# First stage and scan stage in one block, with the first batch's step sizes stored and fetched first

**Trace summary.** How to read it: one execution, slowest core, us unless ns; L and a number is a source line. 1 busy time by engine, 2 the same in 40 slices (tenths; PEclk the granted TensorE clock), 3 DMA queues, 4 the chain that set the end, 5 groups by cost and what they waited for, 6 DMA issues and landing times. The chain is left out here.

```text
span 596.3 us, 8031 instructions
## 1 busy us (share of the span) xinstructions
PE 529.3 (89%) x2728; PEld 237.8 (40%) x2728; DVE 458.3 (77%) x657; ACT 332.1 (56%) x489; POOL 310.3 (52%) x336
## 2 busy tenths in 40 slices
PE   2999227999999999999999998987998999999995
PEld 1533002333333333333333322454555666666553
DVE  6385728599999999999999994863667886877731
ACT  2536829456476665766476601450126776767773
POOL 2000006499979897999979896254762121112110
PEclk9899658699999999999999998997999999999999
DMA  8220591234352534444432211979324443425200
GB/s 265 107 74 22 195 347 67 80 142 159 123 189 73 176 128 141 158 132 153 148 135 88 78 47 39 204 186 160 142 96 98 83 83 62 84 59 87 43 22 18
DMA packets 49514, 69.92 MB, mean 117 GB/s; under 512 B 5195, under 2 KB 26723, under 8 KB 49091
## 3 DMA queue, kind: packets, MB, share of 16 engines
q1 hardware_dynamic: 49315, 69.33, 41.1%
q0 software_dynamic: 160, 0.10, 0.1%
HBM read 57.09 MB, written 11.93 MB: 116 GB/s over the span
## 5 line engine op out<-in xcount | busy, mean ns | idle before, releaser
L776 POOL TENSOR_TENSOR hC<-h,c_rep 128x1024 f32<-128x1024 f32 x64 | 151.0, 2360 | 107.6 <-DVE h L759 105.2
L759 DVE TENSOR_TENSOR_SCAN h<-dA,bank 128x1024 f32<-128x1024 f32 x64 | 146.3, 2286 | 2.1
L1480 DVE TENSOR_REDUCE rowmax<-bank 128x1 f32<-128x384 f32 (+3 forms) x176 | 104.8, 637 | 31.8 <-PE bank L1113 31.4
L675 ACT ACTIVATE dA<-delta_rep,A 128x512 f32<-128x512 f32 (+1 forms) x128 | 81.7, 710 | 29.4 <-DVE h L759 29.2
L782 POOL TENSOR_TENSOR weighted<-hidden,w_rep 128x512 f32<-128x512 f32 x64 | 81.2, 1269 | 9.9 <-PE bank L610 9.0
L749 DVE TENSOR_TENSOR bank<-du_rep,bank 128x1024 f32<-128x1024 f32 x64 | 78.1, 1221 | 3.5 <-issue 2.0
L1345 ACT ACTIVATE probs<-bank 128x896 f32<-128x896 f32 x64 | 59.0, 921 | 35.0 <-PE bank L1156 33.9
L685 ACT ACTIVATE silu_g<-bank 128x512 f32<-128x512 f32 x68 | 38.9, 596 | 68.5 <-PE bank L588 68.3
L588 PE MATMUL bank<-xnP,gate_g 128*128 128x512 f32 x128 | 71.4, 644 | 5.5 <-ACT silu_g L685 5.5
L597 PE MATMUL bank<-xnP,gate_v 128*128 128x512 f32 x128 | 68.8, 619 | 2.2 <-DVE hidden L737 1.7
L610 PE MATMUL bank<-weighted,down 128*128 128x512 f32 x128 | 68.5, 618 | 0.0
(11 more groups left out here) (172 smaller groups left out, 742.5 us busy)
## 6 DMA issues: line engine op xcount, KB each, us to landing
w_rep<-comb_dram SPq DMA_DIRECT2D x64, 256.0 KB, 3.1
delta_rep<-delta_dram SPq DMA_DIRECT2D x32, 256.0 KB, 4.0
du_rep<-du_dram SPq DMA_DIRECT2D x32, 256.0 KB, 3.5
c_rep<-c_dram SPq DMA_DIRECT2D x16, 256.0 KB, 3.3
q_rows<-q_stack SPq DMA_DIRECT2D x16, 192.0 KB, 3.4
k_rows<-k_stack SPq DMA_DIRECT2D x16, 192.0 KB, 4.3
q_free<-q_stack SPq DMA_DIRECT2D x16, 192.0 KB, 4.9
delta_dram<-delta SPq DMA_DIRECT2D x3, 512.0 KB, 5.7
```

Of the source, the lines that this page charges most:

```text
L675: ins = nc.scalar.activation(dA[:, n % A_SLOTS, g, g:], delta_rep[:, r % REP_SLOTS, g, g:], ACT.Exp, scale=scale)
L759: nc.vector.tensor_tensor_scan(row(h[:, n % 2]), row(dA[:, n % A_SLOTS]), row(bank[:, DBU:DBU + 2, :]), 0.0, ALU.mult, ALU.add).then_inc(s ...
L776: nc.gpsimd.tensor_tensor(hC[:, n % C_SLOTS], h[:, n % 2], c_rep[:, q, :].unsqueeze(1).to_broadcast([P, 2, SEQ]), ALU.mult).then_inc(hC_do ...
L1480: nc.vector.reduce_max(rowmax[:, t % 2, i, heads[0]:heads[-1] + 1], src, AX_X).then_inc(max_done, 1)
```

**Old kernel.**

| what | value |
|---|---|
| median of 3 runs | 597.53 us (594.71 to 598.78) |
| the profiled execution: its time, its span | 598.05 us, 596.3 us |
| PE busy | 529.3 us (89%) |
| VectorE (DVE) busy | 458.3 us (77%) |
| ScalarE (ACT) busy | 332.1 us (56%) |
| GpSimd (POOL) busy | 310.3 us (52%) |
| 64 scans on DVE (L759) | 146.3 us, 2286 ns each |
| 64 `hC` products on POOL (L776) | 151.0 us, 2360 ns each |

**Reference program.**

```python
xr = x @ W_in
xi, res = jnp.split(xr, 2, axis=-1)
...
u = jax.nn.silu(xc.transpose(0, 2, 1))
dbc = u @ W_x
...
delta = jax.nn.softplus(delta_r @ W_dt + b_dt)
A = -jnp.exp(A_log)
deltaA = jnp.exp(delta[..., None] * A)
dBu = delta[..., None] * Bm[:, :, None, :] * u[..., None]

def step(h, inp):
    dA_t, dBu_t, C_t = inp
    h = dA_t * h + dBu_t
    y_t = jnp.einsum('bdn,bn->bd', h, C_t)
    return (h, y_t)
...
y = ys.transpose(1, 0, 2) + u * D
y = y * jax.nn.silu(res)
return y @ W_out
```

**Modification.** Both functions now fill one block, and the barrier between them is gone; what it guarded is guarded by semaphores. The tiles of `prepare` lie in tiles of `mix` (`hC`, `dA`, `silu_g`, `h`, `ffn_rows` and others), and one PSUM tensor serves all stages, with other bank numbers in `mix`. Batch 0's exponential, logarithm, `finish` and store come ahead of the last batches' work, and its rows are fetched before the routing weights. At the start of `mix`, ScalarE makes two decays, four silus and then two decays, where it made four decays and then four silus. Renamed semaphores and further aliased tiles are left out of the diff.

```diff
+A_SLOTS, C_SLOTS, G_SLOTS = 6, 4, 5
...
+    shares = T["ffn_rows"][:].rearrange("p k t -> p (k t)")
+    xn = shares.rearrange("p (n c) -> p n c", c=P)
+    small_rows = T["h"][:].rearrange("p a k t -> p (a k t)")
+    gate_w, gate_bias, iota = (small_rows[:, k * EXPERTS:(k + 1) * EXPERTS] for k in range(3))
+    routing = T["silu_g"]
+    by_tile = lambda t, e: t.rearrange("p (n e) -> p n e", e=e)
+    scores, biased = by_tile(routing[:, 0, :], EXPERTS), by_tile(routing[:, 1, :], EXPERTS)
+    hit = routing[:, 2:4, :].rearrange("p k (n e) -> p k n e", e=EXPERTS)
+    top_val, top_f = by_tile(shares[:, 0:8 * TILES], 8), by_tile(shares[:, 8 * TILES:16 * TILES], 8)
...
+    W_in = T["dA"][:, A_SLOTS - 2, 0, :]
+    taps = T["dA"][:, A_SLOTS - 2, 1, :].rearrange("p (k c) -> p k c", c=P)
+    W_tap = T["dA"][:, A_SLOTS - 1, 0, :].rearrange("p (k c) -> p k c", c=P)
...
-    early_du = sb("du", [P, BATCH - 1, HALVES, SEQ])
-    early_delta = sb("delta", [P, BATCH - 1, HALVES, SEQ])
-    delta = [early_delta[:, b] for b in range(BATCH - 1)] + [T["last_delta"][:]]
-    du = [early_du[:, b] for b in range(BATCH - 1)] + [T["last_du"][:]]
+    conv = T["dA"][:, A_SLOTS - 1, 1, :]
+    comb = routing[:, 4, :].rearrange("p (n b e) -> p n b e", n=TPB, b=BATCH)
+    combT = T["hidden_shared"]
+    delta = [T["hC"][:, 0], T["hC"][:, 2], T["delta_rep"][:, REP_SLOTS - 1], T["last_delta"][:]]
+    du = [T["hC"][:, 1], T["hC"][:, 3], T["du_rep"][:, REP_SLOTS - 1], T["last_du"][:]]
...
@@ -172,27 +172,21 @@
         for q in range(QUADS):
             load_c(sp, T, 0, q)
         store_c(1)
+        store_scan(0)
+        sp.wait_ge(delta_out[0], 16)
+        sp.wait_ge(du_out[0], 16)
+        for r in range(2):
+            load_rows(sp, T, r, "delta")
+            load_rows(sp, T, r, "du")
         store_c(2)
         sp.wait_ge(comb_ready, 1)
         sp.dma_start(T["comb_dram"], combT[:]).then_inc(comb_out, 16)
         sp.wait_ge(comb_out, 16)
         for n in range(W_SLOTS):
             load_weights(sp, T, n)
-        store_scan(0)
-        sp.wait_ge(delta_out[0], 16)
-        sp.wait_ge(du_out[0], 16)
-        for r in range(2):
-            load_rows(sp, T, r, "delta")
-            load_rows(sp, T, r, "du")
-        for b in range(1, BATCH - 1):
+        store_c(BATCH - 1)
+        for b in range(1, BATCH):
             store_scan(b)
-        store_c(BATCH - 1)
-        store_scan(BATCH - 1)
-        sp.wait_ge(T["experts_in"], 16 * len(T["expert_loads"]))
-        sp.wait_ge(c_out[1], 16 * (BATCH - 1))
-        for b in range(1, BATCH - 1):
-            sp.wait_ge(delta_out[b], 16)
-            sp.wait_ge(du_out[b], 16)
 
     @block.gpsimd
     def _(pool):
@@ -261,26 +254,27 @@
         nc.scalar.activation(scores[:].rearrange("p a b -> p (a b)"), logits, ACT.Sigmoid).then_inc(scores_ready, 1)
         gates(1)
         low_rank(0)
-        for b in range(2, BATCH):
-            gates(b)
-            absolute(b - 2)
-            low_rank(b - 1)
-        L = BATCH - 1
+        gates(2)
+        absolute(0)
+        low_rank(1)
+        exponential(0)
+        act.wait_ge(small_in, 16 * n_small)
+        nc.scalar.activation(A[:], A[:], ACT.Exp).then_inc(a_ready, 1)
+        logarithm(0)
+        gates(3)
+        absolute(1)
+        low_rank(2)
         act.wait_ge(comb_turned, 1)
         nc.scalar.copy(combT[:], bank[:, COMB, :]).then_inc(comb_ready, 1)
-        for b in range(L - 1):
-            exponential(b)
-        absolute(L - 1)
-        exponential(L - 1)
-        low_rank(L)
-        act.wait_ge(small_in, 16 * n_small)
-        nc.scalar.activation(A[:], A[:], ACT.Exp).then_inc(a_ready, 1)
-        for b in range(L):
-            logarithm(b)
-        absolute(L)
-        exponential(L)
-        logarithm(L)
-        act.wait_ge(comb_ready, 1)
+        exponential(1)
+        absolute(2)
+        low_rank(3)
+        exponential(2)
+        logarithm(1)
+        logarithm(2)
+        absolute(3)
+        exponential(3)
+        logarithm(3)
 
     @block.vector
     def _(dve):
@@ -366,6 +360,14 @@
         convolve(2)
         positive(0)
 
+        def finish(b):
+            dve.wait_ge(zpos_done, b + 1)
+            dve.wait_ge(softlog_ready, b + 1)
+            nc.vector.tensor_tensor(delta[b], zpos[b], delta[b], ALU.add).then_inc(delta_ready, 1)
+            dve.wait_ge(delta_ready, b + 1)
+            dve.wait_ge(u_ready, b + 1)
+            nc.vector.tensor_tensor(du[b], delta[b], u[:, b], ALU.mult).then_inc(du_ready, 1)
+
         nc.vector.tensor_tensor(scores[:], scores[:], hit[:, 0], ALU.mult).then_inc(route, 1)
         dve.wait_ge(route, step + 1)
         nc.vector.reduce_sum(wsum[:], scores[:], AX_X).then_inc(route, 1)
@@ -376,26 +378,16 @@
         nc.vector.tensor_tensor(comb[:].rearrange("p n b e -> p b n e"), by_batch(scores[:]),
                                 by_batch(winv[:].unsqueeze(2).to_broadcast([P, TILES, EXPERTS])),
                                 ALU.mult).then_inc(comb_done, 1)
-        for b in range(3, BATCH):
-            convolve(b)
-        def finish(b):
-            dve.wait_ge(softlog_ready, b + 1)
-            nc.vector.tensor_tensor(delta[b], zpos[b], delta[b], ALU.add).then_inc(delta_ready, 1)
-            dve.wait_ge(delta_ready, b + 1)
-            dve.wait_ge(u_ready, b + 1)
-            nc.vector.tensor_tensor(du[b], delta[b], u[:, b], ALU.mult).then_inc(du_ready, 1)
-
-        for b in range(1, BATCH - 1):
-            positive(b)
-        dve.wait_ge(zpos_done, BATCH - 1)
-        for b in range(BATCH - 1):
-            finish(b)
+        convolve(3)
+        finish(0)
+        positive(1)
         dve.wait_ge(a_ready, 1)
         nc.vector.tensor_scalar(A[:], A[:], -1.0, None, ALU.mult).then_inc(a_neg, 1)
-        positive(BATCH - 1)
-        dve.wait_ge(zpos_done, BATCH)
-        finish(BATCH - 1)
-        dve.wait_ge(a_neg, 1)
+        positive(2)
+        finish(1)
+        positive(3)
+        finish(2)
+        finish(3)
 
     @block.tensor
     def _(pe):
@@ mix @@
-    bank = ctx.enter_context(nc.psum_tensor("bank1", [P, 8, 512], F32))
-    DBU, SUM, B_BANK, V_BANK, O_BANK, G_BANK = 0, 2, 3, 4, 5, 6
+    bank = T["bank"]
+    DBU, G_BANK, B_BANK, SUM, V_BANK, O_BANK = 0, 2, 4, 5, 6, 7
...
+    dA, hC, silu_g, hidden_shared = T["dA"], T["hC"], T["silu_g"], T["hidden_shared"]
+    h = T["h"]
+    hidden, weighted = T["ffn_rows"][:, 0:2], T["ffn_rows"][:, 2:4]
...
-    block = ctx.enter_context(nc.Block())
+    block = T["block"]
...
@@ -542,9 +529,14 @@
                 sp.wait_ge(dBu_done, last_period(r - REP_SLOTS) + 1)
                 load_rows(sp, T, r, "du")
 
+        for b in range(1, BATCH - 1):
+            sp.wait_ge(T["delta_out"][b], 16)
+            sp.wait_ge(T["du_out"][b], 16)
         load_rows(sp, T, 2, "delta")
         load_rows(sp, T, 2, "du")
         for n in range(1, NN):
+            if n == N // 2:
+                sp.wait_ge(T["c_out"][1], 16 * (BATCH - 1))
             if n == N:
                 sp.wait_ge(T["delta_out"][BATCH - 1], 16)
                 sp.wait_ge(T["du_out"][BATCH - 1], 16)
@@ -575,6 +567,8 @@
                 return
             if n > 0:
                 pe.wait_ge(dBu_done, n)
+            else:
+                pe.wait_ge(T["comb_ready"], 1)
             nc.tensor.matmul(bank[:, B_BANK, :], T["sel_b"][:, n % 8 // 2, :], low[0:STATES, n // N, :], start=True,
                              stop=True).then_inc(B_ready, 1)
 
@@ -584,6 +578,8 @@
             b, i = x // M, x % M
             if x >= 2:
                 pe.wait_ge(silu_ready, x - 1)
+            elif x == 0:
+                pe.wait_ge(T["sres_ready"], BATCH)
             w = T["gate_g"][:, i, :] if i < SHARED else T["shared_gate"][:, P:2 * P]
             nc.tensor.matmul(bank[:, G_BANK + x % 2, :], w, xs(b), start=True, stop=True).then_inc(g_ready, 1)
 
@@ -593,6 +589,8 @@
             b, i = x // M, x % M
             if x > 0:
                 pe.wait_ge(hidden_done, x)
+            else:
+                pe.wait_ge(T["zpos_done"], BATCH)
             w = T["gate_v"][:, i, :] if i < SHARED else T["shared_gate"][:, 0:P]
             nc.tensor.matmul(bank[:, V_BANK, :], w, xs(b), start=True, stop=True).then_inc(v_ready, 1)
 
@@ -616,6 +614,8 @@
             if q == 0:
                 if x > 0:
                     pe.wait_ge(y_kept, x)
+                else:
+                    pe.wait_ge(T["skip_ready"], HALVES)
                 nc.tensor.matmul(bank[:, SUM, :], T["skip_diag"][:, x % 2, :], u[:, x // 2, x % 2, :], start=True,
                                  stop=False)
             pe.wait_ge(hC_done, 2 * m + 2)
@@ -692,10 +692,13 @@
             act.wait_ge(down_done, M * (b + 1))
             nc.scalar.copy(xnP[:, b, PAD:], bank[:, O_BANK, :]).then_inc(out_kept, 1)
 
-        for n in range(4):
+        act.wait_ge(T["a_neg"], 1)
+        for n in range(2):
             decay(n)
         for x in range(4):
             silu(x)
```

(55 more changed lines are left out.)

**Estimate beforehand.** VectorE's chain was taken to pace the scan, about 4.2 us a period. First product 12 us earlier plus first hidden row 2.5 us gives 14.5 us, less 1 to 2 us for half clock: 584.5 us, range 577 to 591.

**Effect.** The edit saved 1.4% of the run time.

The change made the kernel faster. The median after is 589.29 us (586.0 to 590.88, 4 runs) against 596.93 us before; the ratio is 0.9862, with a 95% interval of 0.9813 to 0.9912. In a later set of runs the same two kernels took 585.81 and 594.57 us, ratio 0.9833 (0.9766 to 0.99). So the change is worth 7.6 to 8.8 us in these two sets.

A forecast was written before the change was run, and what follows sets the result against it.

The forecast's parts named there:

- That engines stood still at the boundary, and that removing it starts the scan 12 us earlier: Between first stage and scan: VectorE, waiting from 76.2 to 87.96 us, would be free near 75.5 us; first product 12 us earlier.
- That the extra work on ScalarE would be absorbed: Before the last gates: some 6 us added on ScalarE, 3.69 us of it formerly idle; last logarithm still ends near 73 us.
- That the first hidden row comes another 2.5 us earlier and that this reaches the end: Scan start: only two decays precede the silus, so the first hidden row gains another 2.5 us; earlier scan means earlier end.
- That 1 to 2 us be taken off for a longer stall at half clock: Early scan: six decays between two groups of silus leave TensorE idle longer at half clock, taking 1 to 2 us off.
- The feared other side: Before the second silus: TensorE, idle longer, stays at half clock some 20 us more, costing over 15 us; about 600 us.

**Why the prediction was right in its mechanism and too large in its sum.**

**The main cause.** The kernel became 7.6 to 8.8 us faster because VectorE no longer stands at the block boundary between the first stage and the scan. Its products and scans set the pace of the scan stage (in the kernel after it is busy for 9.9 of 10 us from 110 us on). From its last product of the first stage to its first product of the scan it lost 11.8 and 12.6 us in two traces of before and less than 0.1 us in two of after, so that the scan begins at 75.89 and 75.69 us instead of 87.96 and 89.55. With the block boundary and its waits put back into the new kernel, 7.1 us were lost there again, the first product fell back to 82.22 us and the kernel took 590.61 us. With only the old orders put back in one block it began at 76.77 us, ScalarE waited for its rows and the first hidden row for its silu, and the kernel took 589.34 us. With both parts new it took 585.81 us, with before at 594.57. So the orders without the boundary's removal give 4.0 us, its removal without the orders 5.2 us, and both 8.8 us, close to the sum of 9.2. Each of these gains is uncertain by about 2 us or more, as before itself spreads (the interval of the first runs from 2.6 to 7.3 us). A kernel with both parts put back was not run, so a small effect of the new PSUM banks and shared tiles is not excluded.

**That engines stood still at the boundary, and that removing it starts the scan 12 us earlier: right.** The forecast was VectorE free near 75.5 us; it began the first product at 75.89 us. Before, the boundary held it from 76.2 us on for two reasons that the change took away together: stores, of batches 1 and 2 among them, that were issued only behind the fetched rows, from 75.59 us on, and the barrier that waited for them. With the stores issued early but boundary and waits in place, the engines still stood until 79.95 us. Part of the agreement is chance, for the start moves with the execution: it lay 1.6 us later in the second trace of before, and 3.0 us later in one of a kernel that is the same as after up to that point.

**That the extra work on ScalarE would be absorbed: right.** Batch 0's exponential and logarithm and three table loads now come ahead of the last gates (ScalarE's silus of the last batch). They pushed these gates back by 2.75 us, of a cost of some 6 us, and the last logarithm by 0.58 us, which is less than one kernel differs from trace to trace (71.61 and 72.43 us in two of before). Each table load took 1.28 us, and the next activation began 1.30 us after the load did (46.33 to 47.63 us). "ScalarE: Activation LUTs" of the Trainium skill, section "What ACT_TABLE_LOAD costs", gives about 1283 ns for the load, which the trace confirms, and adds about 1380 ns of draining, which does not show here.

**That the first hidden row comes another 2.5 us earlier and that this reaches the end: the step that failed.** A hidden row is the product of an expert's silu and its value that VectorE makes between two products of the scan. The first did come 14.7 us earlier, as forecast. But the two decays that no longer precede the first silus stand ahead of the next ones, and the fourth hidden row then waited 4.05 us for TensorE, whose gate matmul had waited for a silu. With four decays put first again the kernel took 586.07 us against 585.81, and in its trace the scan went from its first product to its sixth in 26.8 us, where after took 28.4. So the new order of decays and silus is worth nothing that the medians show, and not 2.5 us.

**That 1 to 2 us be taken off for a longer stall at half clock: right in kind, mis-sized.** From the first product to the sixth, after took 28.4 us in both its traces. Before took 30.0 us in the trace that the forecast was worked out from and 25.5 us in the second, where the clock was full from 100 us on. Against the second, after gains 2.7 us at the first hidden row and loses 5.6 us behind it. An estimate from the rows gives some 3.6 us of this to half clock: three gate matmuls took 5.15 us where they took 2.94 in the second trace of before, and the third product followed the second after 6.2 us instead of 4.2; and from the gate matmul at 94.22 us to the fourth hidden row it took 3.59 us, where it took 2.03 there, and 1.92 in the new kernel with matmuls added that kept the clock full. The other 2.0 us are the late silus. So the balance behind the first product, forecast at 0.5 to 1.5 us of gain, was a loss of 2.9 us.

This closes the sum of the traces: from the second trace of before to the first of after the first product moves by 13.7 us, the sixth by 10.7, the last hidden row by 10.7, the span by 10.0 (593.5 to 583.5), and the traced times by 9.5 (595.49 to 586.0).

**The base.** The durations came from a single trace, of an execution of 598.05 us whose first periods ran at a granted clock of 0.71 and 0.78, where a second trace of the same program had 1.00. The time lost at the boundary was read rightly from it, but the stall behind the boundary was not that of every execution. From that trace to the first of after the time fell by 12.1 us, nearly the forecast 13; that is luck, for the stall at half clock in that trace of before, which its second trace did not have, made up for what after lost behind its first product. The measured 7.6 to 8.8 us are some 60 to 70% of the forecast, and 589.29 us lies near the upper end of its range. Why the median of the first set (589.29 us) is 3.5 us above that of the second (585.81 us) for the same kernel is not shown.

**The feared other side**, that TensorE, idle longer before the second silus, would stay at half clock for 20 us more, did not come: the clock was full again from about 100 us on.

**What to carry to other kernels.**

A boundary between two stages can cost more than its barrier: here it made the engines wait for the last of the stores that happened to stand ahead of it, and it kept the next stage's first loads, table loads and matmuls from being issued early (with early stores VectorE still lost 4.8 us at the barrier and 2.2 us to the first matmul behind it). Take the boundary out and bring the first needed data forward together, since here the one without the other left about half of the gain. Where an engine feeds two consumers in groups, putting one group earlier can shift the wait to the other, as the decays and silus show: count the period in which the second group is due, not only the first. And before a stall is priced from one trace, take a second one of the same kernel.

**What the runs showed of the hardware.**

In two executions of the same program TensorE stood idle for 3.23 us ahead of the same gate matmul. In one it then ran at half clock (2.08 us for that matmul's two instructions), in the other at full (1.13 us); the granted clock of the stretch from 100 to 110 us was 0.71 and 1.00, and five periods of the scan took 30.0 and 25.5 us accordingly. A difference that was made early came back partly in a later stage for the same kind of reason: with the block boundary put back, the scan ended 7.0 us later than without it but the span only 4.7 us, as TensorE was at half clock for less time in the second layer (granted clock 0.93 and 0.90 in the two stretches of 10 us there, against a single one at 0.66). Three microseconds between two traces need not belong to the edit.
